# Local attention: the mask of tile 1 put four times and that of tile 0 twice, ahead of the turns of the next tile's queries

**Profile.** How to read it: one execution, slowest core, us unless ns; L and a number is a source line. 1 busy time by engine, 2 the same in 40 slices (tenths; PEclk the granted TensorE clock), 3 DMA queues, 4 the chain that set the end, 5 groups by cost and what they waited for, 6 DMA issues and landing times. The chain is left out here.

```text
span 411.0 us, 15236 instructions; the slowest of 8 cores (407.8 to 411.0 us)
## 1 busy us (share of the span) xinstructions
PE 366.1 (89%) x6586; PEld 278.3 (68%) x6586; DVE 275.6 (67%) x570; ACT 164.9 (40%) x342; POOL 158.1 (38%) x229
## 2 busy tenths in 40 slices
PE   2769989989999999999999899899997789987895
PEld 1346868868878878779679588754845675556754
DVE  4348687886985986977977875545368644595543
ACT  3532534335235245253343223222424473544733
POOL 0518576695384293484464563102012000111020
PEclk9987999999999999999999999869999899998999
DMA  6886000000000000000000000000001010010100
GB/s 175 235 247 177 5 3 3 3 4 3 3 3 5 3 4 3 2 3 5 2 3 5 3 3 3 3 2 0 2 0 26 2 28 2 1 28 0 28 2 19
DMA packets 8726, 10.76 MB, mean 26 GB/s; under 512 B 1194, under 2 KB 6740, under 8 KB 8660
## 3 DMA queue, kind: packets, MB, share of 16 engines
q1 hardware_dynamic: 8660, 9.79, 8.8%
HBM read 8.53 MB, written 0.20 MB: 21 GB/s over the span
## 5 line engine op out<-in xcount | busy, mean ns | idle before, releaser
L471 PE MATMUL b_wk<-b_td,b_em 64*64 64x64 f32 x1280 | 46.7, 220 | 4.1 <-DVE b_em L1022 3.7
L851 ACT ACTIVATE b_ysb<-b_wk 128x512 f32<-128x512 f32 x40 | 23.9, 597 | 58.8 <-PE b_wk L471 58.8
L471 PEld LDWEIGHTS b_wk<-b_td,b_em 64*64 64x64 f32 x1280 | 41.6, 135 | 7.1 <-DVE b_em L1022 5.9
L1299 POOL TENSOR_TENSOR b_mt<-b_mt,b_em 128x192 f32<-128x192 f32 x48 | 39.5, 823 | 15.4 <-DVE b_em L1022 15.2
L454 PE MATMUL b_lv<-b_kq,b_kr 64*64 64x64 f32 x1536 | 37.2, 227 | 3.4 <-issue 2.4
L1313 POOL TENSOR_TENSOR b_kr<-b_kr,b_tot 128x256 f32<-128x256 f32 x40 | 26.8, 671 | 30.4 <-PE b_lv L454 30.4
L488 PE MATMUL b_wk<-b_ysb,b_tT 64*64 64x64 f32 x1024 | 38.2, 221 | 0.0
L2082 POOL TENSOR_TENSOR d_qx<-d_qx,d_qc 128x512 f32<-128x512 f32 x6 | 7.6, 1271 | 78.7 <-DVE d_qx L1936 78.7
L454 PEld LDWEIGHTS b_lv<-b_kq,b_kr 64*64 64x64 f32 x1536 | 30.4, 136 | 9.3 <-issue 5.6
L488 PEld LDWEIGHTS b_wk<-b_ysb,b_tT 64*64 64x64 f32 x1024 | 33.8, 134 | 1.8 <-ACT b_ysb L851 0.8
L1022 DVE TENSOR_TENSOR b_em<-b_lv,w_masks 128x512 f32<-128x512 f32 x48 | 32.5, 677 | 3.1 <-PE b_lv L454 2.8
(11 more groups left out here) (302 smaller groups left out, 859.1 us busy)
## 6 DMA issues: line engine op xcount, KB each, us to landing
w_wqkv<-in_wqkv_dram SPq DMA_DIRECT2D x2, 768.0 KB
d_vs<-d_vs SPq DMA_DIRECT2D x8, 130.0 KB, 2.3
w_ff<-in_ff_w_dram SPq DMA_DIRECT2D x3, 256.0 KB, 4.0
w_w<-in_w_dram SPq DMA_DIRECT2D x2, 341.0 KB
w_wv<-in_v_w_dram SPq DMA_DIRECT2D x1, 512.0 KB, 4.8
w_wo<-in_out_w_dram SPq DMA_DIRECT2D x1, 512.0 KB, 10.5
w_awo<-in_wo_dram SPq DMA_DIRECT2D x2, 256.0 KB
w_wqka<-in_k_w_dram SPq DMA_DIRECT2D x1, 448.0 KB, 6.4
```

What stands on the lines that cost most here:

```text
L471: mm = nc.tensor.matmul(wk[r, h, cols(c)], em[r, e_slot(l, h), cols(c)], td[b % 2][r, h, cols(c)], start=True, stop=True)
L851: nc.scalar.activation(ysb[:, :, :], wk[:, :, 0:TC], ACT.Copy).then_inc(y_copy.sem, 1)
L1299: nc.gpsimd.tensor_tensor(v, v, halves(em, (e_slot(l, 0) + 1) * TC + Q, n, True, TC - Q, [2 * TC, 2]), ALU.add).then_inc(mt_up.sem, 1)
```

**Timings so far.**

- time, median of 3 runs: 412.96 us (412.86 to 414.38)
- the profiled execution: 412.78 us, span 411.0 us on core 1
- TensorE busy: 366.1 us (89% of the span), 6586 matmuls
- VectorE busy: 275.6 us (67%)
- ScalarE busy: 164.9 us (40%)
- mask matmuls (L1672): 12, median 379 ns each

**Computes.**

```python
x = x + _L0_attn_ref(_layernorm(x), ...)      # delta attention, 16 heads, and feed-forward
x = x + _L0_ffn_ref(_layernorm(x), ...)       # two layers of the following

def _layer(x, ...):                           # 8 heads of 64, windows of 64 tokens
    q, k, v = jnp.split(shift_token(x) @ wqkv, 3, axis=-1)
    q, k = rotary_xpos(l2norm(q) * qs, l2norm(k) * ksc)
    sim = jnp.einsum('bhwid,bhwjd->bhwij', bq, bk)        # own and previous window
    mask = (i < j) | (i > j + WINDOW) | (j == -1)
    attn = softmax(jnp.where(mask, -big, sim))
    x = x + (attn @ v) @ wo
    ...                                       # layer norm, gated feed-forward, added to x
```

**Change tried.** In each layer the mask of tile 0 is put a second time, between the turned keys of tile 0 and the turned queries of tile 1, and the mask of tile 1 is put four times in place of once, between the scores of tile 0 and the turned queries of tile 2. Each time the same values go to the same banks, ahead of that tile's scores. That makes 28 mask matmuls in place of 12.

```diff
-                def put_mask(layer, c):
+                def put_mask(layer, c, times=1):
...
-                    for e in range(2):
+                    for e in (0, 1) * times:
                         nc.tensor.matmul(pb[:, S[c] + e, :], ones[:, :], view(flags, min(c, 1) * C, [[0, AP2], [1, C]]),
                                          start=True, stop=True)
...
                     put_mask(layer, 0)
                     turn_q(layer, 0)
                     turn_k(layer, 0)
+                    put_mask(layer, 0)
                     turn_q(layer, 1)
                     turn_k(layer, 1)
                     score(layer, 0)
-                    put_mask(layer, 1)
+                    put_mask(layer, 1, 4)
                     turn_q(layer, 2)
                     score(layer, 1)
```

**Predicted.** The prediction took TensorE's waits for VectorE and the lowered clock after them as the cost, with the slowest core setting the time. Core 7's span limited the gain to about 1 us: 412.96 - 1.0 = 412.0 us, range 410.7 to 413.1.

**After the run.** New time over old: 0.9939, so faster.

| | before | after |
|---|---|---|
| time, median of 6 runs each | 413.17 us (412.86 to 414.38) | 410.75 us (409.71 to 411.13) |
| ratio, 95% interval | | 0.9939 (0.9917 to 0.9961) |
| profiled execution | 412.78 us, longest span 411.0 us | 409.95 us, longest span 408.2 us |
| mask matmuls (L1672) | 12, median 379 ns | 28, median 379 ns |
| cores and layers, of 16, whose clock fell at tile 2's turns or scores | 4 | 0 |

The kernel became 0.6% faster, by 2.4 us. In the profile after, the longest span is that of core 0. This is TensorE's timeline there, in the first layer, the answer to the earlier trace rows; its columns are those of that group.

A forecast was written before the change was run, and what follows sets the result against it.

The forecast's parts named there:

- the slow turns and scores: Tile 2's turns and scores on core 1: a lowered clock costs 1.60 and 1.62 us per layer, 3.2 us in all.
- the filler fits: Gap ahead of tile 2's turns: six more masks end at about 320.5 us, the turns start at 321.36 us.
- the clock would hold: Filled gaps ahead of the turns: clock stays at full and core 1 gains up to 3.2 us.
- the way to a slower kernel: Core 6, clock low as filler starts: masks end 0.9 us late per layer, about 414.8 us; slower by over 0.5%: 0.04.
- the whole gains only about 1 us: Whole kernel: core 7, with no fall, still spans 410.0 us against 411.0 us; within 0.5% had chance 0.79.
- A gain of over 0.5%: Whole kernel: the outcome of being faster by over 0.5%, given a chance of 0.17.

**Why the prediction named the right cause and the wrong size.**

The main cause: TensorE's granted clock no longer falls to 1.2 GHz when the queries of tile 2 are turned. Before, TensorE stood idle for 2.28 us ahead of those turns while VectorE rotated the queries, and in some cores and layers (4 of 16 in the profile) the clock fell late in that gap or as the turns ran, at a cost of 1.4 to 1.6 us each time. With the mask of tile 1 put four times in that gap, the gap is 0.98 us, the clock stays at 2.4 GHz in all 16, and the time falls from 413.17 to 410.75 us. With this fill alone, the mask of tile 0 put once, the kernel took 410.78 us; with the other fill alone it took 412.99 us, where runs of the kernel before beside both had a median of 413.97 us. With the six added matmuls of tile 1 moved behind the turns, so that the gap stayed open, it took 415.04 us, and the clock fell in 7 of 16.

- That the slow turns and scores came from a lowered clock after the long gap, and cost the slowest core 3.2 us in its two layers: right. The stretch from the first mask to the end took 96.7 us with two falls, 94.9 to 95.1 us with one and 93.5 us with none.
- That the filler fits: right. It was to end 0.9 us before the turns are released; it ends 0.98 us before.
- That the clock would hold, since 1.60 us of idle time ahead of the first mask had lowered none: right, 0 falls in 32 cores and layers of the two kernels with the gap filled, against 16 in 48 of the three kernels without. It holds among cores alike in the earlier stages too: of those whose mean clock was 0.57 or 0.58 from 264 to 276 us, all five with the gap open fell in the first layer, and none of the four with the gap filled.
- That the way to a slower kernel was a filler that itself meets a low clock: no core showed it in the two profiles with the gap filled. The reading behind it was wrong: it took core 6's mean of 0.72 from 318 to 323 us for a clock already low when the filler would start; that core's clock was 1.00 from 318 to 320 us, while TensorE stood idle, and low only from about 320.2 us, as the turns began (320.28 us). The filler would have run before that, from 318.0 to about 319.3 us.
- That the whole gains only about 1 us, because core 7 spanned 410.0 us without any fall there and would now set the time: wrong, and this is the step that failed. It took one execution's second-longest core for a floor. That span was a draw of the earlier stages: core 7 ended the delta attention's last products latest of all (they began at 260.3 us, on the others at 257.6 to 260.0 us) and then lost the clock in the stage behind them. With the change, 48 spans of cores in six executions run from 403.8 to 409.3 us; none reached 410.0. A gain of over 0.5%, which is what came, had been given a chance of 0.17.
- The same step took one profile as typical of the gain as well. Its longest span was 411.0 us; in 21 other executions of the kernel before, the longest span had a median of 412.2 us and went up to 413.9 us, and 64 of 168 spans of cores were above 409.3 us, the longest with the change. With the mask of tile 1 alone put four times, on the same chip and in the same session, the longest had a median of 409.0 us over seven executions (one reached 410.9 us), and the mean of all spans was 407.1 us against 409.0 us.
- How the falls add up to the whole gain is shown only in part. The 4 falls of 16 in the profile of the kernel before, at 1.6 us, come to 0.8 us per core, and the mean of all spans fell by 1.9 us. The cores' mean granted clock, 0.973 in those 21 executions and 0.977 in the seven with tile 1's fill alone, points to more falls in executions that were not profiled: two falls lowered a core's mean from 0.979 to 0.971 at the same earlier loss, so 0.004 is about one fall per core, or 1.6 us. That is an estimate; without a profile an execution does not show where its clock fell.
- Why the longest span gained more than the mean (3.2 against 1.9 us with tile 1's fill alone) is a reading, not shown: falls that stack on a core that is late already count in full. Before, and with tile 0's fill alone, the one core of each profile with a clock of 0.57 or 0.58 in the stage ahead of the attention fell in both layers and had the longest span of all; the nine cores with 0.72 to 0.78 there fell in neither. But cores with no earlier loss fell too: with tile 0's fill alone one of them fell in both layers and spanned 407.3 us, where the longest was 410.4 us. With the gap filled, the longest cores of the two profiles (408.2 and 409.2 us) had the earlier loss alone.

The Trainium skill, "TensorE: Matmul & The Clock Gate", section "Part 1: The HAM clock gate", puts it so: "the default state is throttled, and activity releases the throttle." The traces agree for this gap: with it open, the same turns met a lowered clock in 16 of 48 cores and layers, and with mask matmuls in it, whose result is already there, in none of 32. The other 32 of the 48 kept the full clock through the same gap, so the gap makes a fall possible and does not settle it.

**What to carry to other kernels.**

A gap in which TensorE waits for another engine can cost time behind it as well as in it (here up to 1.6 us behind 2.28 us): compare the same instructions at both clocks in the chain of waits, and, where the filler ends before the release, as it did here by 0.98 us, work that is repeated in the gap is free. Put it ahead of the wait and not behind it, where it lay on the path with 1.29 us in each layer and kept no clock up. On a kernel whose time is that of the slowest of eight cores, a clock that falls on some cores in some executions must be judged over many spans of cores: the next-longest core of one profile is no floor.

**What the runs showed that was not expected.**

Whether a core's clock falls at a given gap differs from core to core and from execution to execution of one program: of the 16 cores and layers 4, 5 and 7 fell in the three profiles with the gap open. And a third level appeared: cores 2 and 3 of the profile after show a granted clock of 0.81 from 390 to 400 us, which none of the eight shows there in the profile before. The row of core 2:

```profile
390.00:400.00 10.00, 9.63 (x47) 6.56 (x44) 5.64 (x10) 3.91 (x9) 0.90 (x2) 0.81 0.00 0
```

The row of core 1, of the same die, in the same stretch:

```profile
390.00:400.00 10.00, 9.63 (x63) 6.79 (x62) 5.64 (x10) 4.47 (x10) 0.90 (x2) 1.00 0.00 0
```

It cost these two cores 2.2 us (95.7 against 93.5 us from the first mask to the last turns), and they were not the slowest all the same. The same level shows in two other profiles, in spells of under 4 us: with tile 1's fill alone on cores 2 and 3 (near 294 and 359 us), and with the six matmuls behind the turns on cores 0 and 1 (near 298 and 366 us). The spells near 294 and 298 us came before the first mask matmul of those executions, so no added matmul set them off.

The Trainium skill, "TensorE: Matmul & The Clock Gate", under "Seeing it yourself", tells of a peak-current limiter that takes a whole die to 13/16 of the clock (81%) while three of its cores run dense matmuls. The level agrees, but here two cores of the die show it and the other two, at 1.00, do not. Whether the change has a part in the long spell from 389 us on was not tried.
